# The four PSUM banks of a shared ring given out by expected time of release instead of round robin

### What does this kernel compute?

```python
x = x + attn(layernorm(x), Wc_down, Wq_up, Wkv_up, Wc_proj)      # causal, one k and v for all heads
x = x + xattn(layernorm(x), ctx, ctx, W_qkv, b_qkv, W_out, b_out)
x = x + ffn(layernorm(x), gate_w, w1, b1, w2, b2)                # softmax router, top 2 of 14
# attn: latent = x @ Wc_down; q = latent @ Wq_up; k, v = split(latent @ Wkv_up)
#       softmax(mask(q k^T / 4)) v, then @ Wc_proj
```

### Which lines change?

Each ring user's bank is no longer the next in turn. Every bank carries the model time at which its latest user should be done: the user's own time plus a constant, 0.9 for a maximum, 0.3 for `mt` and `yt`, 0.6 for the others. A new user takes the place whose latest such time is the earliest; a maximum may only lie on banks 0-1 or 2-3 of the ring, a single user on any. The waits and the moves of readers are then derived as before. The sorted times are the same.

```diff
+        HELD = {"max": 0.9, "mt": 0.3, "yt": 0.3}
...
-            out, moved, home, before, users, at = [], set(), {}, {}, [None] * RING_BANKS, 0
-            for _, o in put:
+            out, moved, home, before, users, used = [], set(), {}, {}, [None] * RING_BANKS, [-99.0] * RING_BANKS
+            for when, o in put:
                 if o in moved:
                     continue
                 if o[0] in RING_KINDS + TAIL_KINDS:
                     width = max_tiles(o[1])[o[2]][5] if o[0] == "max" else 1
-                    if at + width > RING_BANKS:
-                        at = 0
+                    at = min(range(0, RING_BANKS, width), key=lambda b: max(used[b:b + width]))
                     home[o] = RING_AT + at
                     before[o] = []
                     for b in range(at, at + width):
                         if users[b] is not None and users[b] not in before[o]:
                             before[o].append(users[b])
                         users[b] = o
-                    at = (at + width) % RING_BANKS
+                        used[b] = when + HELD.get(o[0], 0.6)
```

### What did one profiled run look like?

The page is one execution under the profiler, slowest core; times in us unless marked ns, Lnnn a source line. Parts: engine busy times, 40 slices in busy tenths (PEclk is TensorE's granted clock), DMA queues, the critical chain, the costliest instruction groups (busy, mean ns, idle before and its releaser), DMA issues.

```text
span 727.0 us, 14218 instructions
## 1 busy us (share of the span) xinstructions
PE 558.1 (77%) x4851; PEld 297.1 (41%) x4851; DVE 446.3 (61%) x866; ACT 381.0 (52%) x862; POOL 186.5 (26%) x335
## 2 busy tenths in 40 slices
PE   3778888887978888878887888888418999998900
PEld 1422322322232322213223556666317777776700
DVE  2486747767166776678425756756784555555558
ACT  1305535655545555565776656566206776666600
POOL 3010011000010000021412612320114776667422
PEclk9959989998799998999999877899557999999965
DMA  6410000012030000130263534322021222222273
GB/s 221 120 27 2 2 2 1 1 34 41 1 73 3 2 2 1 60 115 32 59 188 62 163 116 124 121 85 81 37 115 53 87 89 82 89 88 81 60 260 108
DMA packets 32288, 52.51 MB, mean 72 GB/s; under 512 B 5220, under 2 KB 22029, under 8 KB 31324
## 3 DMA queue, kind: packets, MB, share of 16 engines
q1 hardware_dynamic: 24320, 33.85, 16.0%
q0 software_dynamic: 4320, 11.80, 5.2%
q10 hardware_dynamic: 3580, 5.96, 2.3%
HBM read 36.92 MB, written 14.29 MB: 70 GB/s over the span
## 4 chain that ended last, share of the span: by engine, by line
PE 53%; DVE 23%; DMA 8%; issue 7%; POOL 5%; ACT 3%; ACTq 1%; DVEq 0%; POOLq 0%
PE ps L1303 9%; DVE nmx L975 7%; PE ps L1258 6%; DMA XN<-by_token,index 6%; PE ps L1400 5%; PE ps L1284 4%; PE ps L1331 4%; PE ps L1264 3%; DVE nm L975 3%; DVE BIGBUF L1149 3%; PE ps L1413 3%; PE ps L1293 2%; PE ps L1202 2%; POOL by_choice L644 2%; PE ps L1308 2%
## 5 line engine op out<-in xcount | busy, mean ns | idle before, releaser
L761 ACT ACTIVATE ARENA<-ps 128x512 f32<-128x512 f32 (+1 forms) x264 | 143.2, 596 | 83.9 <-PE ps L1284 37.8
L975 DVE TENSOR_REDUCE nmx<-ps 128x2 f32<-128x1024 f32 (+3 forms) x108 | 125.7, 1182 | 61.4 <-PE ps L1264 34.2
L975 DVE TENSOR_REDUCE nm<-ps 128x12 f32<-128x924 f32 (+4 forms) x76 | 74.2, 987 | 47.0 <-PE ps L1264 25.9
L628 POOL TENSOR_SCALAR mrest<-nm 128x16 f32<-128x16 f32 x32 | 14.4, 451 | 332.9 <-DVE scratch L984 184.3
L1303 PE MATMUL ps<-ARENA,XN 128*32 128x512 f32 x432 | 83.4, 658 | 0.5
L1258 PE MATMUL ps<-BIGBUF 48*128 48x512 f16 (+3 forms) x384 | 62.1, 358 | 24.5 <-DVE nmx L975 7.1
L1400 PE MATMUL ps<-XN,BIGBUF 128*128 128x128 f16 x1080 | 70.0, 223 | 4.4 <-issue 2.9
L1400 PEld LDWEIGHTS ps<-XN,BIGBUF 128*128 x1080 | 65.8, 100 | 6.9 <-issue 4.1
L1284 PE MATMUL ps<-BIGBUF 51*128 51x512 f16 x288 | 59.2, 407 | 9.6 <-ACT ARENA L761 5.1
L761 ACT ACTIVATE STG<-ps 128x512 f32<-128x512 f32 (+1 forms) x88 | 47.7, 596 | 29.0 <-PE ps L1284 16.3
L644 POOL DMA_INDIRECT by_choice<-XN,dest x45 | 52.4, 1164 | 38.0 <-DVE XN L1122 37.7
(11 more groups left out here) (215 smaller groups left out, 995.9 us busy)
## 6 DMA issues: line engine op xcount, KB each, us to landing
BIGBUF<-in_L_ffn_w_dram SPq DMA_DIRECT2D x20, 512.0 KB, 5.1
query_parts<-BIGBUF SPq DMA_DIRECT2D x16, 256.0 KB, 2.2
BIGBUF<-query_parts SPq DMA_DIRECT2D x16, 256.0 KB, 4.6
XN<-in_L_ffn_w_dram SPq DMA_DIRECT2D x6, 512.0 KB, 5.2
X<-in_x_dram SPq DMA_DIRECT2D x4, 512.0 KB, 5.3
BIGBUF<-query_parts SPq DMA_DIRECT2D x16, 128.0 KB, 3.7
by_token<-XN ACTq DMA_DIRECT2D x4, 512.0 KB, 3.2
BIGBUF<-by_choice SPq DMA_DIRECT2D x8, 256.0 KB, 6.6
```

The lines of the kernel that those rows point to most:

```text
L761: nc.scalar.activation(PRING[q % RING][0:rows], bank(q % RING_AT)[0:rows], ACT.Exp, scale=SCALE).then_inc(p_ready, 1)
L975: ins = nc.vector.tensor_reduce(dst.rearrange("p (a h) -> p a h", a=width)[:, :, h0:h0 + nh], ps[:, ring_home[o]:ring_home[o] + width, 0:n ...
```

### How fast was the old version?

| | |
|---|---|
| median of 3 | 734.51 us (731.94 to 736.53) |
| profiled execution, time | 728.79 us |
| its span | 727.0 us |
| granted clock of TensorE | 0.875 of full |
| TensorE busy | 558.1 us, 77% |
| VectorE busy | 446.3 us, 61% |
| ScalarE busy | 381.0 us, 52% |
| chain that ended last | PE 53%, DVE 23%, DMA 8%, issue 7% |

### What did the forecast say?

TensorE was taken as nearly the limit in the attention, busy 307 of 370 us. Saving 5 us of its waits there and perhaps 0.5 us before 110 us gave 734.5 - 5.5 = 729 us, range 719 to 738.

### Faster or slower?

Slower: a run takes 1.2% more time than it did.

| | before | changed |
|---|---|---|
| first comparison, median | 733.23 us (4 runs, 729.42 to 736.53) | 744.12 us (4 runs, 735.88 to 746.25) |
| ratio, 95% interval | | 1.0122 (1.0065 to 1.0179) |
| second comparison, median | 734.49 us (30 runs, 728.14 to 740.92) | 736.05 us (9 runs, 729.62 to 741.69) |
| ratio, 95% interval | | 1.0033 (0.9983 to 1.0082) |
| profiled execution, time and span | 728.79, 727.0 us | 744.68, 742.7 us |

The change was forecast to bring 729 us. The first comparison found it 1.2% slower; the second, with many more runs, 0.3% slower with an interval that holds 1.

The account below looks back on a forecast made before the run.

Parts of the forecast that it names:

- About 31 us of TensorE's waits: Attention, 110 to 480 us: waits of maximum matmuls and small users that can belong to the four-bank ring, about 31 us.
- half go away: Attention: half of the 31 us of bank waits counted as avoidable, about 15 us.
- two thirds of that: Attention: share of the avoidable 15 us expected to be taken up by waits for MP, the exponentials and VectorE.
- 5.5 us stay: Whole kernel: net gain, 5 us in the attention and perhaps 0.5 us before 110 us.
- The slow side: Attention: 0.3 too short, 32 maxima each wait some 0.3 us for ScalarE's copy, about 742 us; over 1% slower 0.12.
- the 5 us forecast: Attention, 110 to 480 us: waiting saved after other waits take up two thirds of the avoidable 15 us; 5 us left.
- the price list: Forecast's pricing of saved TensorE waits as saved time: 5 us in the attention, perhaps 0.5 us before 110 us.
- The nine rows: Attention: nine TensorE waits counted as ring waits, 8.6 + 5.7 + 3.2 + 3.0 + 2.6 + 2.8 + 2.1 + 1.9 + 1.2 us.
- the 2.1 us for L933: Attention: one of the nine waits counted as ring waits in the sum of about 31 us; 2.1 us.

### Why was the prediction wrong?

**What the prediction said.** About 31 us of TensorE's waits in the attention belong to the ring; half go away; two thirds of that is taken up by other waits; 5.5 us stay, 729 us. The slow side was to come from the assumed 0.3 for `mt`, each later maximum waiting for ScalarE.

**The main cause of the measured outcome.** TensorE's clock, and not its waiting, made the first comparison. Up to the output addition of the last tile of cross attention, the profile before takes 509.6 us, of which TensorE is busy 412.1 and idle 97.5; the changed kernel's takes 522.8, busy 429.5 and idle 93.3. Waiting fell by 4.2 us, near the 5 us forecast; the same matmuls took 17.4 us more; the sum is the 13.2 us that this part lost. In a second pair of profiles of the same two kernels waiting fell from 98.4 to 95.9 us, busy time rose only from 412.4 to 414.9, and the part took 510.8 us in both. The two times are not quite independent: where the clock is low, matmuls last longer and cover part of a wait (the first stage below has 7.0 us of idle time at 0.78 and 7.4 at 0.93). By stages, cut where the same work ends (the output additions of tiles 1, 4, 13 and 16 of self attention; columns as everywhere: PE, PEld, DVE, ACT and POOL busy, then granted clock). Before:

```profile
69.20:117.90 48.70, 40.63 (x260) 13.78 (x260) 29.08 (x36) 23.31 (x52) 5.52 (x19) 0.93 0.01 2
117.90:307.40 189.50, 159.08 (x1051) 54.56 (x1053) 124.35 (x188) 105.89 (x207) 11.79 (x47) 0.92 0.08 21
307.40:398.50 91.10, 73.84 (x540) 25.57 (x540) 51.21 (x73) 61.80 (x116) 21.60 (x45) 0.96 0.34 91
398.50:509.60 111.10, 90.56 (x1140) 67.53 (x1140) 71.96 (x204) 67.94 (x133) 30.28 (x79) 0.83 0.37 114
```

Changed:

```profile
71.10:125.90 54.80, 47.80 (x262) 15.56 (x260) 29.45 (x36) 23.34 (x51) 5.53 (x20) 0.78 0.01 1
125.90:309.10 183.20, 154.35 (x1053) 53.04 (x1053) 124.12 (x188) 105.81 (x207) 11.93 (x47) 0.95 0.08 22
309.10:408.10 99.00, 80.41 (x536) 26.82 (x534) 50.77 (x72) 62.39 (x116) 21.60 (x45) 0.86 0.30 84
408.10:522.80 114.70, 97.81 (x1144) 71.50 (x1144) 72.21 (x204) 68.09 (x132) 30.27 (x79) 0.77 0.36 110
```

Changed, a second profile of the same kernel:

```profile
70.20:118.30 48.10, 40.68 (x261) 14.47 (x260) 29.12 (x36) 23.12 (x51) 5.53 (x19) 0.93 0.01 2
118.30:299.50 181.20, 152.41 (x1053) 52.21 (x1051) 123.92 (x189) 105.73 (x207) 11.94 (x47) 0.97 0.09 22
299.50:397.10 97.60, 78.66 (x536) 25.80 (x534) 51.14 (x74) 62.12 (x116) 21.61 (x45) 0.90 0.31 85
397.10:510.80 113.70, 94.46 (x1144) 68.93 (x1144) 72.06 (x204) 67.88 (x132) 30.30 (x79) 0.80 0.37 111
```

In each row the length is the busy time of TensorE plus its idle time, and the clock column explains the difference of the busy times, since the matmuls are the same. A second profile of the kernel before took 49.5, 187.7, 91.1 and 111.0 us.

**Which part is the execution's and which the kernel's.** The first row lost 6.1 us in one profile of the change (54.8 against 48.7) and gained 0.6 in the other (48.1): this is the execution, not the placement. The other three recur. In the second row both profiles of the change are ahead of both of before, by 4.5 to 8.3 us; in the third behind, by 6.5 to 7.9; in the fourth behind, by 2.6 to 3.7. A kernel with the new rule in the early part only took 184.9 us in the second row, one with it in the late part only 189.5, as before: the gain there goes with the placement. The three rows together take 391.7 and 389.8 us before, 396.9 and 392.5 changed, a loss of 0.8 to 7.1 us that, like the times, is near noise: with 9 runs of the changed kernel against 30 of the one before the ratio was 1.0033 (0.9983 to 1.0082), where 4 against 4 had given 1.0122 (1.0065 to 1.0179). The size of the effect that these runs allow lies between 0.2% faster and 0.8% slower. The recurring loss does not stand in one place: from the 15th to the 16th tile one profile of the change takes 35.2 us at 0.81, the other 31.7 at 0.95.

**Why the clock differs although the work does not.** The same short stall leaves the clock alone in one execution and sets it back in another. Windows of 2 us at the same point of the work, both of the changed kernel, the second profile first:

```profile
71.00:73.00 2.00, 1.11 (x12) 0.46 (x6) 1.91 (x3) 1.08 (x2) 0.00 (x0) 1.00 0.02 8
73.00:75.00 2.00, 1.69 (x14) 0.41 (x13) 1.97 (x4) 1.22 (x3) 0.00 (x0) 1.00 0.00 0
75.00:77.00 2.00, 1.86 (x13) 0.97 (x10) 1.04 (x2) 1.38 (x3) 0.00 (x0) 1.00 0.03 6
```

```profile
72.00:74.00 2.00, 1.11 (x10) 0.51 (x6) 1.98 (x3) 1.08 (x2) 0.00 (x0) 1.00 0.02 4
74.00:76.00 2.00, 1.70 (x9) 0.40 (x11) 1.88 (x4) 1.22 (x3) 0.00 (x0) 0.58 0.00 0
76.00:78.00 2.00, 2.00 (x12) 0.39 (x4) 0.64 (x1) 0.11 (x1) 0.00 (x0) 0.50 0.03 6
```

TensorE is busy 1.11 and then 1.69 or 1.70 us in both, and waits for the same reductions; behind it the clock stays at 1.00 in one and is 0.50, the lower of its two levels, in the other. The same is seen late in the self attention, where both kernels wait 1.97 us for the same split of `q`: before, TensorE is busy 0.84 and 1.19 us in the two windows from 380 to 384 us and the clock stays at 1.00; changed, it is busy 0.05 and 1.99 us from 386 to 390 us and the clock is at 0.50 until about 402 us; in the second profile of the changed kernel it is 0.57 and 0.58 in the two windows behind that wait, from 380 to 384 us, and 1.00 from there on. What decides is not told by the activity in these rows. The Trainium skill, "TensorE: Matmul & The Clock Gate", section "What's actually happening", says that the window in which TensorE's activity is watched is free-running and does not reset when a kernel starts, and that the same kernel therefore varies from run to run; by that rule, the trace agrees, with 54.8 and 48.1 us for one stage of one kernel. That the phase is what differed is argued from this and was not measured.

**The step that failed.** Two steps. First, the price list had one clock: it took 4 to 5 us of saved waiting as 4 to 5 us of saved time, in a kernel whose runs, unchanged, span 727.34 to 744.94 us over all comparisons, and put no term for the clock beside it. A range for one comparison had to be wider upwards. Second, the forecast of what takes the saved waits' place was wrong. Half of 31 us was to go away, and MP, the exponentials and VectorE were to take two thirds of that back. These are TensorE's waits in us at equal work, from the 4th tile's output addition to the last, in two profiles of each kernel:

| TensorE's waits | before | changed |
|---|---|---|
| maxima, for reductions and for the reader of the output transposes | 15.9, 16.7 | 12.0, 12.5 |
| for POOL's split maxima (MP) | 16.5, 16.5 | 13.8, 12.9 |
| for the exponentials | 9.1, 9.1 | 9.3, 9.1 |
| for ScalarE's copies of `mt` and `yt` | 3.3, 3.3 | 8.0, 11.0 |

The nine rows that made up the 31 us fell from 29.5 to 20.7 us at equal work in the first pair of profiles, by 9 and not by 15. MP and the exponentials took nothing of that back; what grew is the wait for the two copies, which the forecast had at nothing in its main line. The slow side that it named had them, with the assumed 0.3 for `mt`, but at the wrong place: each of 32 maxima was to wait some 0.3 us for a copy of `mt`, 10 us in all. The maxima's own waits for it fell, from 2.8 to 1.0 and 1.4 us. It is the output transposes (L1316) that now wait for it, 4.3 and 6.2 us where before there were none: ten of them lie on the bank of an `mt` two users ahead, before none. Maxima wait 1.0 and 1.7 us for a copy of `yt`. Together the copies cost 4.7 and 7.7 us more. Counted in the placement itself, before, 8 of 184 maxima must wait for the ring user directly ahead of them, and all of these users are maxima; changed, 35 must, 27 of them for an `mt` or a `yt`. The sum of 31 us was itself 2 us too long: the 2.1 us for L933 is the wait of `xt` for its input, and no ring wait. That the total of the waiting fell by about what was forecast is therefore in part luck.

**A wait that the rule makes by a wrong constant.** It counts 0.6 for `q`, and `q` is read 1.0 to 1.1 later. With the rule used only for the last part of the attention, the trace equals that of before to 0.1 us until the 14th tile. Then a maximum on the pair of a fresh `q` waits 1.69 us for the `q`'s split, where before it waits for nothing; behind the next wait, of 1.08 us in both, the clock falls, eight matmuls take 1.87 us instead of 0.99, and the 15th tile ends 3.1 us late, 1.7 us of it idle time and 1.4 busy. The wait is the placement's: all four profiles with the new rule there and without filling have it (1.68 or 1.69 us; the changed kernel's maxima wait 4.7 us for this split in all, against 3.0). The clock behind it is not: the changed kernel's first profile has both waits and keeps it. Over the whole kernel the late part alone took 735.72 us, a ratio of 1.0044 (1.0005 to 1.0084), the only one of the partial changes whose interval leaves out 1, and narrowly, among four of them; that the time as a whole is longer is suggested by it and not shown. No kernel was run with 1.1 for `q`; by the rule alone, that maximum would then no longer lie on a `q`, and what it would wait for instead is not measured.

**What was ruled out.** Aligned pairs with round robin took 732.51 us, a ratio of 0.9999 (0.9965 to 1.0032): alignment by itself costs nothing that shows. The earliest free place without alignment took 733.69 us, 0.9998 (0.9957 to 1.0040). The rule in the early part alone took 736.34 us, 1.0013 (0.9978 to 1.0048): 4.2 us ahead at the 13th tile and 2.9 behind at the 15th, so a gain inside the attention was given back within two tiles. There its `q` matmuls wait 1.98 and 1.30 us for banks that before has free. The aligned round robin, which arrives later than before, waits the same (1.98 and 1.31 us), so the earlier arrival does not make these waits. Between the 13th and the 15th tile the kernel before takes 60.3 us in both profiles and every other placement more, 63.4 to 67.4: its round robin happens to stand well there.

**What stays open.** Whether a placement would gain if the clock were held at full: matmuls on zeros put ahead of the waits of both kernels made them 743.98 and 746.21 us and left the clock at 0.91 to 0.96 where they stood, so that question was not answered; only that the two differ by 0.1% there too. And of the loss after the 13th tile only the idle part is traced to bank waits; the busy part, 1.4 to 4.0 us between the 13th and the 15th tile, is clock, and whether a placement makes the clock fall there more often than another was not measured with more than two profiles of one kernel.

### What carries over to other kernels?

Before pricing saved waits of one or two microseconds on TensorE, cut two profiles of the same unchanged kernel at the same points of the work and see how much one stage moves by the clock alone; here 6.7 us, more than the whole forecast gain. Split every difference into busy and idle time of TensorE: a rise of busy time with equal instructions was clock here, and more runs are needed before it is read as the change. An allocator that goes by modelled release times is only as good as its constants: take each from the place of the reader in the order (`q` 1.1, not 0.6, which no run has tried), and see which engine ends the waits afterwards, since a smaller wait for one engine may be a new one for another.

### What did the runs show of the hardware?

The same 1.97 us stall of TensorE was followed by full clock in the kernel before, and in two profiles of the changed one by some 3 us around 0.57 and by some 14 us at half clock. One stage of one kernel took 54.8 us at 0.78 and 48.1 us at 0.93 in two executions. Adding 142 matmuls on zero weights to fill waits cut the idle time in the attention by 17.2 us (97.5 to 80.3), yet raised the busy time by 33.3 us (412.1 to 445.4), and did not keep the clock at full; 16.2 us of the rise stand in the cross attention, which has no filling (106.8 for 90.6 us busy, clock 0.68 for 0.83).
